# Attention over 40 fields: queries and keys projected apart in layers 1 and 2, each head's scores on its own 64 rows and in its own bank

### What is the reference?

```python
def _mha(x, Wq, Wk, Wv, Wr, lnw, lnb, H, no):          # H = 2 heads, no = 64
    def heads(W):
        return jnp.einsum('bfi,oi->bfo', x, W).reshape(Bx, Fx, H, no).transpose(0, 2, 1, 3)
    q, k, v = (heads(Wq), heads(Wk), heads(Wv))
    att = jax.nn.softmax(jnp.einsum('bhfd,bhgd->bhfg', q, k) / np.sqrt(no), axis=-1)
    o = jnp.einsum('bhfg,bhgd->bhfd', att, v)
    o = o.transpose(0, 2, 1, 3).reshape(Bx, Fx, H * no)
    o = jax.nn.relu(o + jnp.einsum('bfi,oi->bfo', x, Wr))
    mu = jnp.mean(o, axis=-1, keepdims=True)
    var = jnp.mean((o - mu) ** 2, axis=-1, keepdims=True)
    return (o - mu) * jax.lax.rsqrt(var + LN_EPS) * lnw + lnb
h = x                                                   # (512, 40, 64), float32
for (Wq, Wk, Wv, Wr, lnw, lnb), nu, nh in zip(layers, NUM_UNITS, NUM_HEADS):   # 3 layers
    h = _mha(h, Wq, Wk, Wv, Wr, lnw, lnb, nh, nu)       # (512, 40, 128)
return jax.nn.sigmoid(h.reshape(h.shape[0], -1) @ Wf.T + bf)                   # (512, 1)
```

### Which lines change?

In layers 1 and 2 the weights of queries and keys are no longer multiplied with each other. `y_ps` bank 0 takes the queries of both heads (128 rows: 64 a head), bank 1 the keys of both. ScalarE writes the high part of the queries straight into the padded windows `q_hi`, and VectorE the low part into `q_lo`, so `spread` goes in these layers. `scores` multiplies head by head, over the 64 rows of that head, 40 columns at a time, into a bank for each head: twice the products, with half the rows and half the columns. `s_ps` takes a second bank for that, and the transposed stream `xt_ps` moves into bank 0 of `y_ps`: its transposes wait until the low part of the queries before is out of that bank. The weights of a layer are folded with the affine matrix in two products of 256 columns in the second bank of `s_ps`; `scores_weights` and `copy_qk` go. Maxima and shifts read the scores head by head from the two banks and write in the order of before.

```diff
--- before.py
+++ after.py
@@ -35,6 +35,8 @@
 EPS = 1e-5
 
 W_SCALE = 64.0
+
+QK_SCALE = W_SCALE ** 0.5
 P_SCALE = 64.0
 S_SCALE = 1.0 / HD ** 0.5 / W_SCALE
 
@@ -71,7 +73,6 @@
         w12_in = sb("w12_in", [D, LAYERS - 1, 4, D])
         ln_in = sb("ln_in", [D, 2, LAYERS - 1])
         affine = sb("affine", [D, LAYERS - 1, D])
-        w_qk = sb("w_qk", [D, 2, D])
         a_hi = sb("a_hi", [D, LAYERS, H, D], f16)
         a_lo = sb("a_lo", [D, LAYERS, H, D], f16)
         vr_hi = sb("vr_hi", [D, LAYERS, 2 * D], f16)
@@ -124,8 +125,11 @@
         y_ps = pb("y_ps", H)
         vr_ps = pb("vr_ps", 2)
         pt_ps = pb("pt_ps", 2)
-        s_ps, xt_ps = pb("s_ps"), pb("xt_ps")
-        w_ps = xt_ps
+        s_ps = pb("s_ps", H)
+
+
+        xt_ps = y_ps
+        w_ps = s_ps[:, 512:1024]
 
         def a_view(l):
 
@@ -150,7 +154,6 @@
         q_done = sem("q_done")
         pt_padded = sem("pt_padded")
         affine_built = sem("affine_built")
-        qk_copied = sem("qk_copied")
         layer_weights_ready = sem("layer_weights_ready")
         a_ready = sem("a_ready")
         vr_hi_done = sem("vr_hi_done")
@@ -260,10 +263,21 @@
             n = tiles(k) * SPT
             return buf[:, k % PAD_BUFS, PAD:PAD + n * P].rearrange("p (n w) -> p n w", w=P)[:, :, 0:F]
 
-        def q_window(buf, k, n):
+        def q_window(buf, k, n, rows=slice(0, D)):
 
             at = PAD + n * P - n % SPT * F
-            return buf[:, k % PAD_BUFS, at:at + WIDE]
+            return buf[rows, k % PAD_BUFS, at:at + WIDE]
+
+        def scores_view(k):
+
+            nt = tiles(k)
+            if layer(k) == 0:
+                return s_ps[0:P, 0:nt * H * F].rearrange("p (a f) -> p a f", f=F)
+            return s_ps[0:P, :].rearrange("p (h c) -> p h c", h=H)[:, :, 0:nt * F].rearrange("p h (t f) -> p h t f", f=F)
+
+        def maxima_view(k):
+            th = tiles(k) * H
+            return smax[:, 0:th] if layer(k) == 0 else smax[:, 0:th].rearrange("p (h t) -> p h t", h=H)
 
         def by_sample(ap, n):
             return ap.rearrange("p (n f) -> p n f", n=n)
@@ -501,18 +515,17 @@
 
                 if k == 0:
                     act.wait_ge(q_hi_zeroed, 1)
-                if k == STREAMS:
-                    act.wait_ge(q_lo_zeroed, PAD_BUFS)
                 if exists(k - PAD_BUFS):
                     act.wait_ge(scores_ready, k - PAD_BUFS + 1)
                 x_lo_wait(act, k)
-                for buf, q in ((x0, q_hi),) if layer(k) == 0 else ((x_hi, q_hi), (x_lo, q_lo)):
-                    ins = act.activation(q_columns(q, k), by_sample(x_columns(buf, k), tiles(k) * SPT), ACT.Copy)
-                ins.then_inc(q_done, 1)
+                act.activation(q_columns(q_hi, k), by_sample(x_columns(x0, k), tiles(k) * SPT), ACT.Copy).then_inc(q_done, 1)
 
             def a_high(l):
-                act.wait_ge(a_ready, H * (l + 1))
-                act.activation(a_hi[:, l, :, :], a_view(l), ACT.Copy, scale=W_SCALE).then_inc(a_hi_done, 1)
+                if l == 0:
+                    act.wait_ge(a_ready, H)
+                else:
+                    act.wait_ge(layer_weights_ready, l)
+                act.activation(a_hi[:, l, :, :], a_view(l), ACT.Copy, scale=W_SCALE if l == 0 else QK_SCALE).then_inc(a_hi_done, 1)
 
             def vr_weights_high(l):
                 source = w0_vr_in[:] if l == 0 else w_ps[:, 2 * D:4 * D]
@@ -522,13 +535,14 @@
                     act.wait_ge(layer_weights_ready, l)
                 act.activation(vr_hi[:, l, :], source, ACT.Copy, scale=W_SCALE).then_inc(vr_hi_done, 1)
 
-            def copy_qk(l):
-                act.wait_ge(layer_weights_ready, l)
-                act.activation(w_qk[:].rearrange("p n d -> p (n d)"), w_ps[:, 0:2 * D], ACT.Copy).then_inc(qk_copied, 1)
-
             def copy_y_hi(k, h):
                 cols = tiles(k) * P
                 act.wait_ge(y_ready, H * k + h + 1)
+                if layer(k) > 0 and h == 0:
+
+                    act.wait_ge(scores_ready, k - PAD_BUFS + 1)
+                    act.activation(q_columns(q_hi, k), by_sample(y_ps[:, 0:cols], tiles(k) * SPT), ACT.Copy).then_inc(y_hi_copied, 1)
+                    return
                 if exists(k - 1):
                     act.wait_ge(scores_ready, k)
                 act.activation(y_hi[:, h, 0:cols], y_ps[:, h * 512:h * 512 + cols], ACT.Copy).then_inc(y_hi_copied, 1)
@@ -616,7 +630,7 @@
                 copy_x_hi(2)
                 vr_weights_high(0)
                 copy_x_hi(3)
-                copy_qk(1)
+                a_high(1)
                 vr_weights_high(1)
                 spread(2)
                 copy_y_hi(2, 0)
@@ -627,7 +641,6 @@
                 copy_pt_hi(0, 0)
                 copy_v_hi(0)
                 copy_pt_hi(0, 1)
-                a_high(1)
                 spread(3)
                 copy_y_hi(3, 0)
                 copy_x_hi(5)
@@ -639,7 +652,7 @@
                 copy_y0_lo(3)
                 copy_v_hi(1)
                 copy_pt_hi(1, 1)
-                copy_qk(2)
+                a_high(2)
                 vr_weights_high(2)
                 spread(4)
                 copy_y_hi(4, 0)
@@ -655,7 +668,6 @@
                 copy_v_hi(2)
                 spread(5)
                 copy_y_hi(5, 0)
-                a_high(2)
                 add_eps(1)
                 negate_means(1)
                 exp(4)
@@ -667,7 +679,6 @@
                 copy_pt_hi(3, 0)
                 copy_pt_hi(3, 1)
                 copy_v_hi(3)
-                spread(6)
                 copy_y_hi(6, 0)
                 copy_y_hi(6, 1)
                 add_eps(2)
@@ -681,7 +692,6 @@
 
             def slot(k):
                 copy_v_hi(k - 2)
-                spread(k + 1)
                 copy_y_hi(k + 1, 0)
                 copy_y_hi(k + 1, 1)
                 add_eps(k - 3)
@@ -697,7 +707,6 @@
             def end():
                 copy_v_hi(14)
                 sum_weighed(12)
-                spread(17)
                 copy_y_hi(17, 0)
                 copy_y_hi(17, 1)
                 add_eps(13)
@@ -773,7 +782,8 @@
 
             def a_low(l):
                 dve.wait_ge(a_hi_done, l + 1)
-                dve.scalar_tensor_tensor(a_lo[:, l, :, :], a_view(l), W_SCALE, a_hi[:, l, :, :], ALU.mult, ALU.subtract)\
+                dve.scalar_tensor_tensor(a_lo[:, l, :, :], a_view(l), W_SCALE if l == 0 else QK_SCALE, a_hi[:, l, :, :],
+                                         ALU.mult, ALU.subtract)\
                     .then_inc(a_lo_done, 1)
 
             def vr_weights_low(l):
@@ -786,23 +796,28 @@
 
                 cols = tiles(k) * P
                 dve.wait_ge(y_hi_copied, H * k + end)
+                if layer(k) > 0 and first == 0:
+                    dve.tensor_tensor(q_columns(q_lo, k), by_sample(y_ps[:, 0:cols], tiles(k) * SPT), q_columns(q_hi, k),
+                                      ALU.subtract).then_inc(y_lo_copied, 1)
+                    return
                 dve.tensor_tensor(y_lo[:, first:end, 0:cols],
                                   y_ps[:].rearrange("p (h c) -> p h c", h=H)[:, first:end, 0:cols],
                                   y_hi[:, first:end, 0:cols], ALU.subtract).then_inc(y_lo_copied, end - first)
 
             def maxima(k):
-                th = tiles(k) * H
-                scores = s_ps[0:P, 0:th * F].rearrange("p (a f) -> p a f", f=F)
                 dve.wait_ge(scores_ready, k + 1)
-                dve.tensor_reduce(smax[:, 0:th], scores, AX.X, ALU.max).then_inc(max_done, 1)
+                dve.tensor_reduce(maxima_view(k), scores_view(k), AX.X, ALU.max).then_inc(max_done, 1)
 
             def shift(k):
-                th = tiles(k) * H
-                scores = s_ps[0:P, 0:th * F].rearrange("p (a f) -> p a f", f=F)
+                nt, th = tiles(k), tiles(k) * H
                 dve.wait_ge(max_done, k + 1)
-                dve.tensor_tensor(shifted[:, 0:th, :], scores,
-                                  smax[:, 0:th].rearrange("p (a b) -> p a b", b=1).to_broadcast([P, th, F]),
-                                  ALU.subtract).then_inc(shift_done, 1)
+                if layer(k) == 0:
+                    to = shifted[:, 0:th, :]
+                    top = smax[:, 0:th].rearrange("p (a b) -> p a b", b=1).to_broadcast([P, th, F])
+                else:
+                    to = shifted[:, 0:th, :].rearrange("p (t h) f -> p h t f", h=H)
+                    top = smax[:, 0:th].rearrange("p (h t b) -> p h t b", h=H, b=1).to_broadcast([P, H, nt, F])
+                dve.tensor_tensor(to, scores_view(k), top, ALU.subtract).then_inc(shift_done, 1)
 
             def sum_exps(k):
                 th = tiles(k) * H
@@ -1072,29 +1087,18 @@
 
                 pe.wait_ge(w12_loaded[l - 1], 16)
                 pe.wait_ge(affine_built, 2 * l)
-                pe.wait_ge(a_lo_done, l)
-                w = w12_in[:, l - 1, :, :]
-                for n in (Q, K):
```

(56 more changed lines are left out.)

### Where does the old version spend its time?

How to read it: one execution, slowest core, us unless ns; L and a number is a source line. 1 busy time by engine, 2 the same in 40 slices (tenths; PEclk the granted TensorE clock), 3 DMA queues, 4 the chain that set the end, 5 groups by cost and what they waited for, 6 DMA issues and landing times. The chain is left out here.

```text
span 110.5 us, 4021 instructions; the slowest of 8 cores (109.6 to 110.5 us)
## 1 busy us (share of the span) xinstructions
PE 99.9 (90%) x1416; PEld 81.2 (73%) x1416; DVE 103.8 (94%) x351; ACT 94.1 (85%) x257; POOL 86.4 (78%) x146
## 2 busy tenths in 40 slices
PE   5899799999899999999999999999999999996700
PEld 1337577887778797879798989797888897974600
DVE  5785989999999999999999999999999999999992
ACT  4655999999899899989898898998999887859950
POOL 6950399599999999999687999798999747569770
PEclk9999999999999999999999999999999999999996
DMA  3789100000000000000000000000000000000000
GB/s 84 90 183 328 34 0 6 3 9 0 3 0 6 0 0 6 0 6 0 0 9 3 0 6 0 0 6 0 0 6 0 9 0 3 9 0 0 0 0 0
DMA packets 1408, 2.23 MB, mean 20 GB/s; under 512 B 309, under 2 KB 1005, under 8 KB 1389
## 3 DMA queue, kind: packets, MB, share of 16 engines
q1 hardware_dynamic: 1309, 1.90, 7.2%
q10 hardware_dynamic: 80, 0.09, 0.2%
HBM read 1.99 MB, written 0.00 MB: 18 GB/s over the span
## 5 line engine op out<-in xcount | busy, mean ns | idle before, releaser
L384 POOL TENSOR_TENSOR probs<-expd,rsum_own 120x480 f32<-120x480 f32 (+1 forms) x36 | 32.5, 925 | 1.5 <-POOL rsum_own L372 0.2
L534 ACT ACTIVATE y_hi<-y_ps 128x480 f16<-128x480 f32 (+1 forms) x36 | 18.9, 538 | 4.9 <-PE s_ps L1198 2.3
L395 POOL TENSOR_TENSOR rstd<-var_eps,minus_half 120x4 f32<-120x4 f32 (+1 forms) x18 | 17.2, 958 | 6.4 <-ACT var_eps L594 6.2
L1198 PE MATMUL s_ps<-y_hi,q_hi 128*128 128x80 f16 x198 | 21.4, 205 | 0.8 <-DVE y_lo L789 0.8
L1198 PE MATMUL s_ps<-y_lo,q_hi 128*128 128x80 f16 x198 | 21.4, 205 | 0.0
L401 POOL TENSOR_SCALAR normed<-o_sb,neg_mean,rstd 120x128 f32<-120x128 f32 x44 | 19.3, 453 | 2.1 <-POOL rstd L395 2.1
L832 DVE TENSOR_TENSOR pt_lo<-pt_ps,pt_hi 120x480 f16<-120x480 f32 (+3 forms) x25 | 19.8, 806 | 0.3 <-ACT pt_hi L565 0.2
L1198 PEld LDWEIGHTS s_ps<-y_hi,q_hi 128*128 128x128 f16 x198 | 18.7, 102 | 1.8 <-ACT y_hi L534 1.2
L1198 PEld LDWEIGHTS s_ps<-y_lo,q_hi 128*128 128x128 f16 x198 | 18.6, 102 | 0.4 <-issue 0.2
L789 DVE TENSOR_TENSOR y_lo<-y_ps,y_hi 128x480 f16<-128x480 f32 (+1 forms) x32 | 18.2, 603 | 0.3 <-ACT y_hi L534 0.2
L565 ACT ACTIVATE pt_hi<-pt_ps 120x480 f16<-120x480 f32 (+1 forms) x36 | 17.8, 554 | 0.2 <-PE pt_ps L1210 0.2
(11 more groups left out here) (137 smaller groups left out, 300.5 us busy)
## 6 DMA issues: line engine op xcount, KB each, us to landing
w_in<-in_w SPq DMA_DIRECT2D x2, 256.0 KB, 6.8
x_t<-in_x SPq DMA_DIRECT2D x1, 420.0 KB, 7.4
x_t<-in_x SPq DMA_DIRECT2D x2, 120.0 KB, 4.8
x_t<-in_x SPq DMA_DIRECT2D x1, 240.0 KB, 6.4
read_out_in<-in_read_out SPq DMA_DIRECT2D x1, 180.5 KB, 7.5
w_qk_in<-in_w_qk SPq DMA_DIRECT2D x1, 128.0 KB, 2.5
w_vr_in<-in_w_vr SPq DMA_DIRECT2D x1, 128.0 KB, 5.7
x_t<-in_x ACTq DMA_DIRECT2D x1, 90.0 KB, 2.7
```

The source lines that it names most:

```text
L384: pool.tensor_tensor(probs[:, half * TILES:half * TILES + nt, :, :], expd[:, k % 2, own, :].rearrange("p a (s f) -> p a s f", s=1).to_broa ...
L395: pool.tensor_tensor(rstd[:, k % NORM_BUFS, 0:nt], var_eps[:, k % 2, 0:nt], minus_half[:, 0:nt], ALU.pow).then_inc(rstd_done, 1)
L534: act.activation(y_hi[:, h, 0:cols], y_ps[:, h * 512:h * 512 + cols], ACT.Copy).then_inc(y_hi_copied, 1)
L1198: ins = pe.matmul(s_ps[:, t * H * F:(t + 1) * H * F], xs, y, start=(s == 0 and m == 0), stop=(s == SPT - 1 and m == len(parts) - 1))
```

### What were the times without the change?

| what | value |
|---|---|
| median of 3 runs | 112.5 us (112.29 to 113.0) |
| the profiled execution, its own time | 112.23 us |
| its span on the slowest core | 110.5 us (cores: 109.6 to 110.5) |
| TensorE (PE) busy | 99.9 us, 90% |
| VectorE (DVE) busy | 103.8 us, 94% |
| ScalarE (ACT) busy | 94.1 us, 85% |
| GpSimd (POOL) busy | 86.4 us, 78% |
| granted TensorE clock, mean of a core | 0.98 to 0.99 |

### Faster or slower?

Run time went up by 2.8%.

The kernel with the change takes 115.82 us (115.42 to 116.13) against 112.48 us for the kernel before: ratio 1.028, 95% interval 1.024 to 1.033, so 3.3 us slower. In the profiled execution the spans of the cores grew from 109.6 to 110.5 us to 112.3 to 114.4 us.

What follows compares the result with a forecast made beforehand. Three engines were taken as full together in layer 1, VectorE without slack. From 112.5 us, minus 0.4 at the start, plus 0.3 for the wait, minus about 0.2 at both ends, gave 112.2 us, between 110.7 and 117.2 us.

Steps and rivals of the forecast that it cites:

- In layer 1 VectorE has no slack, so a freer ScalarE gains nothing in the steady state: Layer 1 steady state: VectorE runs without a gap, 5.15 us a unit; two fewer ScalarE copies gain close to nothing.
- If the two heads run side by side, a pair of score products costs at least 29 ns: TensorE scores, four-tile unit: 36 pairs at 29 ns take 1.05 us instead of 1.3 us, 0.25 us less.
- The new wait costs about 0.3 us in all: Stream transposes, layer 1: TensorE loses up to 0.5 us lead, half regained; 0.1 us in some of six units, perhaps 0.3 us.
- 0.4 us less at the start: At the start: the heads' weight products and their copies go, on engines that were full, saving 0.4 us.
- In layer 2 the 5.87 us of VectorE hide the wait: Layer 2: extra dot products make a VectorE unit 5.87 us long, which hides the new wait of TensorE.
- 0.2 us less from a freer ScalarE at both ends: Both ends of the kernel: a freer ScalarE saves about 0.2 us, taking 112.4 us to 112.2 us.
- The way to slower that was named: Heads do not overlap: 0.7 us more TensorE in six layer 1 units, 116.6 us; slower by over 1% had chance 0.35.

### Why was the prediction wrong?

The prediction was no change, 112.2 us in a range from 110.7 to 117.2 us; the kernel took 115.82 us, 2.8% more. The main cause is the new place of the transposed stream, in the bank of the queries, with the wait and the order that it brings. Put alone into the kernel before, it takes the time from 112.73 to 117.06 us, a ratio of 1.038 (1.032 to 1.043), more than the whole change (1.028). The order of the first stream transposes alone gave 1.004 (1.001 to 1.008). The rest of the change, with faster scores and no spreads, gives back about 1.0 us. By the starts of the maxima on VectorE the loss is 0.8 us where the first stream of layer 1 is transposed (by unit 5), 1.8 us from unit 7 to unit 13, which is layer 1 and the turn to layer 2, and 0.4 us behind that.

- **In layer 1 VectorE has no slack, so a freer ScalarE gains nothing in the steady state.** The reading of the kernel before was right: VectorE was busy for 20.00 of 20 us there, and its instructions kept their lengths within 3%. Its own work sets 5.0 to 5.6 us a unit (5.3 us in the mean of layer 1), and a chain that gets longer than that costs at once. ScalarE's busy time fell from 94.1 to 83.6 us. What that gave beside the shared bank is part of the 1.0 us above and was not measured by itself.
- **If the two heads run side by side, a pair of score products costs at least 29 ns; 0.25 us less for four tiles.** The two heads did run side by side. The pair stepped by 25 ns, and the products of four tiles with the turn to the projection took 1.01 us instead of 1.3 us; a further 0.09 us went ahead of the first pair. With the heads in series a single product stepped by 25 ns too and the kernel took 123.40 us. The Trainium skill, page "TensorE: Matmul & The Clock Gate", section "Part 3: Packing small matmuls — row/col tiling", says that small products placed on different row groups of the array run concurrently; the trace agrees, with 25 ns for a pair and for one alone. The Trainium skill, page "TensorEngine Tiling (Array Packing)", section "Instruction Overhead", puts a floor of about 60 cycles on a product, so that 40 columns cost as much as 60; the trace agrees, 25 ns at the granted clock of 1.00 (2.4 GHz) being 60 cycles.
- **The new wait costs about 0.3 us in all: TensorE loses a lead of 0.5 us, the shorter scores give half of it back.** This is the step that failed. It compared the lost lead with the time saved on TensorE, as if that engine's own order were all that the wait lengthens. (Its numbers did not close either: half of 0.5 us is 0.25 us, and it went on with 0.1 us.) The wait, on TensorE, for VectorE to have taken the low part of the queries out of the shared bank, closes a ring: low part of the probabilities, values' low part, maxima, moments, shift, queries' low part on VectorE (3.18 us); stream transposes on TensorE (0.14 us to start, 0.60 us long); the copies of the stream and of the probabilities on ScalarE (0.12 and 1.50 us); 0.13 us to VectorE again. That is 5.67 us, and no score product is in it. VectorE's own work in that unit is 5.16 us by the kernel before. With the shared bank alone in the kernel before, score products as they were, the same unit took the same 5.67 us; with the stream moved out of the queries' bank, small score products in place, it took 5.15 us. This is one unit of six. In others the low part of the queries comes late, as ScalarE's copy of them waits up to 1.23 us for TensorE's projections, which stand behind the score products; that chain goes on through the same wait, and there the rest of the change does give something back: layer 1 lost 2.4 us with the shared bank alone and 1.8 us with the whole change (maxima 0.82 us late at unit 7, 2.66 us at unit 13), not 0.3 us.
- **0.4 us less at the start, since weight products and copies go.** Wrong in sign. From unit 0 to unit 4 nothing moved (0.02 us or less); VectorE is busy there for 4.8 to 5.0 of every 5 us from 15 us on, and its work is the same. Then 0.8 us were lost, as the first stream transposes now come behind those of the probabilities: the kernel before with that order alone shows 0.77 us from unit 5 on. The new wait would have held them about as long (until 30.68 us, where they started at 30.82), so the two are not to be told apart in the kernel with the change. The prediction had no term for either.
- **In layer 2 the 5.87 us of VectorE hide the wait.** Nearly right: 0.4 us were lost from unit 13 to the last.
- **0.2 us less from a freer ScalarE at both ends.** Did not come: from the last maxima to the end both kernels take the same time, and the first units kept their distances.
- **The way to slower that was named**, heads that do not overlap, 116.6 us, came near the measured time by a mechanism that did not happen. With the score products of the two heads one after the other the time was 123.40 us, 7.6 us above the change, against 4.4 us reckoned: it was thought to hide in layer 2, where the maxima fell 2.9 us further behind (0.4 us with the change as it is).

What is shown and what is not: that the shared bank with its order costs more than the change as a whole is shown by the run with it alone. That the rest of the change gains about 1 us with the shared bank in place is the difference of two runs whose intervals meet, and of their traces (4.09 and 3.04 us). What it would gain with a bank of its own for the stream was not tried: two banks for the scores leave none. The ring is read from the trace; that its unit took 5.67 us with the shared bank alone and 5.15 us with the stream in another bank supports it. Three tries to shorten it kept the time at 115.7 to 116.5 us: with the stream in the scores' bank TensorE waited for the stream's low part ahead of the scores, with the probabilities first it waited ahead of the projections, and with the queries' low part before the shift the exponentials waited. In each of them another wait grew, so none measures by its time what the wait in the queries' bank costs.

### What carries over to other kernels?

Where one in-order engine is full, a new wait on it is not to be priced by the lead that the waiting engine loses. Follow the new edge round, through every engine back to where it began, add up the instructions in the order in which each engine runs them, and compare the ring with the full engine's own work in a round; time saved on instructions that are not in the ring gives nothing back. Do this for every kind of unit, as the longest ring can be another one in the next (here through VectorE and ScalarE in one, through TensorE's score products in another). If the ring is longer, moving the shared buffer or swapping neighbours may only hand the wait on to the next user, as three runs did here; and an instruction that a diff moves in a start-up sequence needs a term of its own in the sum (here 0.8 us).

### What did the runs show of the hardware?

- Products of 64 rows and 40 columns on the two halves of the rows, each half into its own bank, ran two for the price of one: 25 ns a pair, 25 ns a single one, at a granted clock of 1.00. Before the change a product of 64 columns stepped by 29 ns and one of 80 by 36 ns.
- The turn from products of 128 rows to such of 64 and back is not free. The last values' product of 256 columns started at 60.34 us and such products step by 0.11 us, but the first score pair started at 60.54 us instead of 60.45; the projection behind the last pair came 0.11 us after it instead of 0.025. That is about 0.18 us a unit, half of what the faster pairs save on a unit of four tiles (36 x (36 - 25) ns = 0.4 us). With the heads in series it is there as well. No run changed the turn alone, so what it costs in time is not shown.
